# Softmax probabilities split first and turned by a DMA instead of TensorE, in a fused Perceiver block

## What was changed

The scaled probabilities E are split in SBUF before they are turned: ScalarE makes the high half (PH), GpSimd the low half (PL). Both halves of a step, 128 x 1024 16-bit numbers, are turned by one transposing DMA (DT), issued by SyncE, into a ring of four buffers that the product PV reads. The T events on TensorE, ScalarE and VectorE are gone, with their PSUM bank. E has four slots instead of two, and prob, the split probabilities, has two. The scaling on GpSimd is now two operations with a scalar for each partition instead of one with a broadcast operand. The event list ORDER is another one throughout, PV of a step can come an iteration later, the weights' quantization has moved within iteration 1, and the DMA scratch size is set to 1024.

```diff
-BANKED = ("S", "T", "PV", ...
+NE, NP, NT = 4, 2, 4
+BANKED = ("S", "PV", ...
 ORDER = [
-    ("S", 1), ("PV", 0), ("qp", 1, 3), ("CX", 3), ("T", 0), ("EX", 1), ("RC", 1),
...
+    ("PH", 0), ("RB",), ("PL", 0), ("DT", 0), ("q", 3), ("EX", 1), ("out", 3), ("F1a",), ("S", 2), ("RC", 1),
...
+    ("AT", 0, 1), ("S", 12), ("S", 13), ("DT", 8), ("PH", 9), ("PL", 9), ("F4b", 0), ("F4c", 0), ("q", 4),
+    ("DT", 9), ("EX", 12), ("EX", 13), ("PH", 10), ("PL", 10), ("PH", 11), ("PL", 11), ("F4", 1, 0), ("F4", 1, 1),
...
+    ("PL", 13), ("RC", 14), ("q", 5), ("EX", 15), ("RC", 15), ("XB",), ("AX", 1), ("PV", 8), ("PV", 9), ("PV", 10),
...
-        E = sb("E", [P, 2, 2, NK], F32)
-        pT_hi, pT_lo = sb("pT_hi", [P, 2, 2, QH * S], F16), sb("pT_lo", [P, 2, 2, QH * S], F16)
+        E = sb("E", [P, NE, 2, 2, P], F32)
+        prob = sb("prob", [P, NP, 2, 2, 2, P], F16)
+        pT = sb("pT", [P, NT, 2, 2, QH * S], F16)
...
+                    elif k == "DT":
+                        sp.wait_ge(p_low, 16 * i + (e[1] + 1))
+                        sp.sem_inc(sp_passed, 1)
+                        if it.key != 0 or e[1] >= NT:
+                            sp.wait_ge(full, it.pv_full(e[1] - NT))
+                            sp.sem_inc(sp_passed, 1)
+                        sp.dma_start_transpose(pT[:, e[1] % NT].rearrange("p h t (j q) -> p (h t j) q", j=2),
+                                               prob[:, e[1] % NP].rearrange("p h t j k -> p (h t j k)")).then_inc(pT_in[e[1] % NT], 16)
...
-                pool.tensor_tensor(E[:, slot], E[:, slot], rden[:, slot, :].unsqueeze(2).broadcast_to([P, 2, NK]),
-                                   ALU.mult).then_inc(scaled, 1)
+                for j in range(2):
+                    last = pool.tensor_scalar(E[:, slot, :, j, :], E[:, slot, :, j, :], rden[:, slot, j:j + 1], 1.0, ALU.mult, ALU.mult)
+                last.then_inc(scaled, 1)
...
+                    elif k == "PL":
+                        pool.wait_ge(p_high, 16 * i + (e[1] + 1))
+                        pool.tensor_tensor(flat(prob[:, e[1] % NP, 1]), flat(E[:, e[1] % NE]), flat(prob[:, e[1] % NP, 0]),
+                                           ALU.subtract).then_inc(p_low, 1)
...
-                    elif k == "T":
-                        act.activation(pT_hi[:, e[1] % 2], two(bank[:]), ACT.Copy).then_inc(hi_ready, 1)
+                    elif k == "PH":
+                        act.wait_ge(scaled, 16 * i + (e[1] + 1))
+                        if it.key > 0 or e[1] >= NP:
+                            act.wait_ge(*pT_landed(i, e[1] - NP))
+                        act.activation(flat(prob[:, e[1] % NP, 0]), flat(E[:, e[1] % NE]), ACT.Copy).then_inc(p_high, 1)
...
-                    elif k == "T":
-                        low(pT_lo[:, e[1] % 2], two(bank[:]), pT_hi[:, e[1] % 2]).then_inc(moved_d, 1)
...
-                    elif k == "T":
-                        pe.wait_ge(scaled, 16 * i + (s + 1))
-                        for kt in range(2):
-                            for j in range(2):
-                                last = pe.transpose(bank[...], E[:, s % 2, j, kt * P:(kt + 1) * P], ident[:])
                     elif k == "PV":
-                            whole(("T", s))
+                        pe.wait_ge(*pT_landed(i, e[1]))
```

More of the change, by code:

```diff
@@ L38 @@
 NBANK = 8
-BANKED = ("S", "T", "PV", "qp", "q", "lnT", "out", "y", "A2", "Aq", "Ak", "Av", "AS", "AT", "APV",
+NE, NP, NT = 4, 2, 4
+BANKED = ("S", "PV", "qp", "q", "lnT", "out", "y", "A2", "Aq", "Ak", "Av", "AS", "AT", "APV",
           "F2", "F3", "F4", "F5", "F6", "WS")
-PAIRED = ("T", "PV", "qp", "q", "lnT", "out", "A2", "Aq", "Ak", "Av", "AT", "F2")
+PAIRED = ("PV", "qp", "q", "lnT", "out", "A2", "Aq", "Ak", "Av", "AT", "F2")
 ORDER = [
[25 rows of a table removed]
[21 rows of a table added]
 ]
@@ L108 @@
 WEIGHTS = {
[1 row of a table removed]
+    (0, 0): [("WQ", 3), ("LW", 0)],
     (0, 2): [("W", 0), ("LW", 1)], (0, 6): [("W", 1), ("LW", 2)], (0, 10): [("W", 2), ("LW", 3)],
[2 rows of a table removed]
+    (1, 0): [("W", 3)],
+}
+QUANTIZE = {
+    ("F4", 1, 1): [("WS", 3), ("WT", 3), ("WU", 3), ("LW", 4), ("W", 4)],
+    ("F6",): [("WS", 4), ("WT", 4), ("WU", 4)],
 }
@@ L116, with last_pv @@
             ("q", 1), ("qp", 0, 2), ("qp", 0, 3), ("WK", 1), ("WQ", 2), ("S", 0), ("C0", 1), ("EX", 0), ("RC", 0),
-            ("C0", 2), ("qp", 1, 0), ("WK", 2), ("WK", 3)]
+            ("C0", 2), ("qp", 1, 0), ("WK", 2), ("WK", 3), ("C0", 3)]
+STEP = ("S", "EX", "RC", "PH", "PL", "DT", "PV")
+def last_pv(c):
+    k = 4 * c + 3
+    return ("PV", k if ("PV", k) in ORDER else k - STEPS)
 def present(e, i):
@@ L123, in present @@
     k = e[0]
[L124 to L129, removed]
+    if k in STEP:
+        return 0 <= i + e[1] // STEPS < NG
     if k in ("qp", "q"):
@@ L148, in events @@
             out.append(e)
-            if e[0] == "T":
+            if e[0] == "DT":
                 out += WEIGHTS.get((i, e[1]), [])
+        elif i == 1:
+            out += QUANTIZE.get(e, [])
     return out
@@ L224, in thru, with pv_full @@
         return self.before(f, sum(f(x) for x in self.events[:n + 1]))
+    def pv_full(self, k):
+        if ("PV", k) in self.events:
+            return self.thru(n_full, ("PV", k))
+        return self.thru_last(n_full, ("PV", k + STEPS))
     def bank(self, e):
@@ L252, in bank_free @@
         f = n_moved_a if freed_by_act(own) else n_moved_d
-        return f, it.thru(f, release_event(own))
+        return [(f, it.thru(f, release_event(own)))]
     if it.key < 0:
-        return None
+        return []
     found = {}
@@ L262, in bank_free @@
             found.setdefault(f, []).append(sum(f(y) for y in l[l.index(release_event(x)) + 1:]))
[L263 to L266, removed]
+    return [(f, it.before(f, -min(after))) for f, after in found.items()]
 def program(nc, x, ctx_n, ctx_t, wq, wkT, wv, wo, bo, w2q, w2k, w2v, gamma, beta, w1T, w2T, cw, cb, dist, out):
@@ L302, in program @@
         qp_hi, qp_lo = sb("qp_hi", [P, 2, KD, GB, QH, S], F16), sb("qp_lo", [P, 2, KD, GB, QH, S], F16)
-        E = sb("E", [P, 2, 2, NK], F32)
-        nmax, den, rden = sb("nmax", [P, 2, 2], F32), sb("den", [P, 2, 2], F32), sb("rden", [P, 2, 2], F32)
-        pT_hi, pT_lo = sb("pT_hi", [P, 2, 2, QH * S], F16), sb("pT_lo", [P, 2, 2, QH * S], F16)
+        E = sb("E", [P, NE, 2, 2, P], F32)
+        nmax, den, rden = sb("nmax", [P, NE, 2], F32), sb("den", [P, NE, 2], F32), sb("rden", [P, NE, 2], F32)
+        prob = sb("prob", [P, NP, 2, 2, 2, P], F16)
+        pT = sb("pT", [P, NT, 2, 2, QH * S], F16)
         o_hi, o_lo = sb("o_hi", [P, 2, KD * QH, GT], F16), sb("o_lo", [P, 2, KD * QH, GT], F16)
@@ L358, in program @@
         x_in, xn_done, xres_in, xres_b = sem("x_in"), sem("xn_done"), sem("xres_in"), sem("xres_biased")
-        max_done, exp_done, rden_done, scaled = sem("max_done"), sem("exp_done"), sem("rden_done"), sem("scaled")
+        max_done, rden_done, scaled = sem("max_done"), sem("rden_done"), sem("scaled")
+        p_high, p_low, pT_in = sem("p_high"), sem("p_low"), [sem(f"pT_in{n}") for n in range(NT)]
+        sp_passed, pool_passed = sem("sp_passed"), sem("pool_passed")
         st_ready = {c: sem(f"stats_ready{c}") for c in "XAOF"}
@@ L374, in program, with pT_landed @@
         two = lambda t: t.rearrange("p (k t) -> p k t", k=2)
+        def pT_landed(i, k):
+            return pT_in[k % NT], 16 * (STEPS // NT) * i + 16 * (k // NT + 1)
         def iterations(eng, body):
@@ L502, in scale @@
                 pool.wait_ge(rden_done, idx + 1)
-                pool.tensor_tensor(E[:, slot], E[:, slot], rden[:, slot, :].unsqueeze(2).broadcast_to([P, 2, NK]),
-                                   ALU.mult).then_inc(scaled, 1)
+                pool.sem_inc(pool_passed, 1)
+                for j in range(2):
+                    last = pool.tensor_scalar(E[:, slot, :, j, :], E[:, slot, :, j, :], rden[:, slot, j:j + 1], 1.0, ALU.mult, ALU.mult)
+                last.then_inc(scaled, 1)
             def body(it):
@@ L512, in body @@
                     elif k == "RC":
-                        scale(16 * i + e[1], e[1] % 2)
+                        scale(16 * i + e[1], e[1] % NE)
+                    elif k == "PL":
+                        pool.wait_ge(p_high, 16 * i + (e[1] + 1))
+                        flat = lambda t: t.rearrange("p t j k -> p (t j k)")
+                        pool.tensor_tensor(flat(prob[:, e[1] % NP, 1]), flat(E[:, e[1] % NE]), flat(prob[:, e[1] % NP, 0]),
+                                           ALU.subtract).then_inc(p_low, 1)
                     elif k == "CX":
@@ L588, in body @@
                                        ACT.Copy).then_inc(hi_ready, 1)
-                    elif k == "T":
-                        act.activation(pT_hi[:, e[1] % 2], two(bank[:]), ACT.Copy).then_inc(hi_ready, 1)
+                    elif k == "PH":
+                        act.wait_ge(scaled, 16 * i + (e[1] + 1))
```

(46 more changed lines are left out.)

## The program it belongs to

```python
# x: (64, 64, 256), ctx_1024: (64, 256, 256); 16 heads of 64 in the cross-attention
x = x + cross_attention(_layernorm(x), ctx_1024, Wq, Wkv, Wo, bo)
x = x + self_attention_with_distances(_layernorm(x), Wq, Wk, Wv, ln_gamma, ln_beta)
x = x + quantized_ffn(_layernorm(x), w1, conv_w, conv_b, w2)

def cross_attention(x1, x2, Wq, Wkv, Wo, bo):
    q, k, v = split_heads(x1 @ Wq), *split_heads_2(x2 @ Wkv)
    attn = softmax(einsum('bhid,bhjd->bhij', q, k) * 64 ** -0.5)
    out = einsum('bhij,bhjd->bhid', attn, v)
    return merge_heads(out) @ Wo + bo
```

## The kernel as it stood

| | before |
|---|---|
| time, median of 3 (lowest to highest) | 1618.16 us (1616.81 to 1620.47) |
| the profiled execution's own time | 1622.69 us |
| its span in the trace | 1620.9 us |
| TensorE matmul, busy | 1523.8 us (94%) |
| VectorE, busy | 1374.7 us (85%) |
| ScalarE, busy | 1195.2 us (74%) |
| GpSimd, busy | 703.5 us (43%) |
| chain of waits, by engine | PE 89%, DVE 5%, ACT 4%, POOL 2% |
| DMA moved | 61.40 MB, mean 38 GB/s |

### Profiler output for the unedited kernel

One profiled execution on the slowest core, in us unless ns is written; L12 is line 12 of the kernel. 1 busy time (PEld: TensorE's weight loads), 2 busy tenths in 40 slices (PEclk: granted clock), 3 DMA queues, 4 the chain that ended last, 5 costly groups with the idle time before them and its releaser, 6 DMA issues.

```text
span 1620.9 us, 45468 instructions
## 1 busy us (share of the span) xinstructions
PE 1523.8 (94%) x16068; PEld 1318.5 (81%) x16068; DVE 1374.7 (85%) x2719; ACT 1195.2 (74%) x2684; POOL 703.5 (43%) x1134
## 2 busy tenths in 40 slices
PE   3889999999999999999999999999999999999843
PEld 2768788888988888888888888898888889888632
DVE  5768989898998989899898989889898989989564
ACT  4666677878777787878777787877778787877433
POOL 3224372734436272543636263453627354353320
PEclk9999999999999999999999999999999999999876
DMA  6221010101101010110102020110101011000000
GB/s 153 73 72 60 21 54 21 60 21 34 35 15 58 21 60 21 41 40 15 47 21 60 21 60 21 34 31 17 60 21 60 21 34 46 15 28 9 14 14 7
DMA packets 59696, 61.40 MB, mean 38 GB/s; under 512 B 5648, under 2 KB 56976, under 8 KB 59536
## 3 DMA queue, kind: packets, MB, share of 16 engines
q1 hardware_dynamic: 59536, 58.92, 12.5%
HBM read 50.51 MB, written 4.19 MB: 34 GB/s over the span
## 4 chain that ended last, share of the span: by engine, by line
PE 89%; DVE 5%; ACT 4%; POOL 2%; issue 1%; SPq 0%; DMA 0%; DVEq 0%; POOLq 0%; ACTq 0%
PE bank L911 53%; PE bank L981 7%; PE bank L956 7%; PE bank L1007 5%; PE bank L1079 3%; PE bank L1051 3%; PE bank L1097 2%; PE bank L1059 2%; PE bank L1086 2%; PE bank L1069 1%; PE bank L1040 1%; PE bank L1024 1%; PE bank L1092 1%; ACT E L617 1%; PE bank L934 0%
## 5 line engine op out<-in xcount | busy, mean ns | idle before, releaser
L503 POOL TENSOR_TENSOR E<-E,rden 128x512 f32<-128x512 f32 x256 | 265.8, 1041 | 560.5 <-DVE rden L717 560.3
L911 PE MATMUL bank<-pT_hi,c_hi 128*128 128x256 f16 x1024 | 279.7, 273 | 9.9 <-ACT E L617 8.2
L911 PE MATMUL bank<-c_hi,qp_hi 128*128 128x256 f16 x1024 | 281.2, 275 | 3.4 <-DVE qp_lo L696 3.2
L911 PE MATMUL bank<-c_lo,qp_hi 128*128 128x256 f16 x1024 | 281.2, 275 | 0.0
L911 PE MATMUL bank<-c_hi,qp_lo 128*128 128x256 f16 x1024 | 281.1, 275 | 0.0
L911 PE MATMUL bank<-pT_hi,c_lo 128*128 128x256 f16 x1024 | 279.4, 273 | 0.0
L911 PE MATMUL bank<-pT_lo,c_hi 128*128 128x256 f16 x1024 | 279.3, 273 | 0.0
L593 ACT ACTIVATE o_hi<-bank 128x512 f16<-128x512 f32 x256 | 153.4, 600 | 143.2 <-PE bank L911 141.1
L617 ACT ACTIVATE E<-bank,nmax 128x256 f32<-128x256 f32 x512 | 238.7, 481 | 15.7 <-DVE nmax L712 15.4
L590 ACT ACTIVATE pT_hi<-bank 128x512 f16<-128x512 f32 x256 | 152.9, 597 | 105.4 <-PE bank L981 105.3
L696 DVE TENSOR_TENSOR o_lo<-bank,o_hi 128x512 f16<-128x512 f32 x256 | 174.7, 687 | 36.5 <-ACT o_hi L593 33.5
(11 more groups left out here) (183 smaller groups left out, 4127.5 us busy)
## 6 DMA issues: line engine op xcount, KB each, us to landing
cst<-in_ctx_n SPq DMA_DIRECT2D x64, 256.0 KB, 2.8
cst<-in_ctx_t SPq DMA_DIRECT2D x64, 256.0 KB, 3.6
xin<-in_x SPq DMA_DIRECT2D x16, 256.0 KB, 3.4
x<-in_x SPq DMA_DIRECT2D x16, 256.0 KB, 3.2
kd<-k SPq DMA_DIRECT2D x128, 32.0 KB, 2.0
out_dram<-yo SPq DMA_DIRECT2D x16, 256.0 KB, 3.0
sT<-in_wq SPq DMA_DIRECT2D x4, 256.0 KB, 8.3
o_hi<-in_wkT SPq DMA_DIRECT2D x4, 256.0 KB, 5.9
```

Of the source, the lines that this page charges most:

```text
L503: pool.tensor_tensor(E[:, slot], E[:, slot], rden[:, slot, :].unsqueeze(2).broadcast_to([P, 2, NK]), ALU.mult).then_inc(scaled, 1)
L911: last = pe.matmul(o, a, b, start=(k == 0), stop=(k == n - 1))
```

## Timing with the edit

The kernel now needs 1.0% more time.

The changed kernel takes 1632.77 us (median of five; 1627.75 to 1644.36) against 1618.16 us before: ratio 1.0104, 95% interval 1.0059 to 1.0148. It is about 1% slower, where about 6% faster was forecast. The profiled execution spans 1642.5 us; it is the slowest of the five, so numbers from its trace are a little worse than the median.

A forecast was written before the change was run, and what follows sets the result against it. TensorE, busy in all 200 us of both interior stretches, was taken as the bound. From 1618 us, 113 us of removed transposes came off and 20 us for waits, fill and drain were added: 1525 us, range 1495 to 1615.

The forecast's parts named there:

- Removing the transposes saves 113 us on TensorE: Four probability transposes of each step: 0.44 us of TensorE per set, 256 sets, 113 us off the end.
- VectorE, ScalarE and GpSimd keep up, at about 1200, 1195 and 970 us: VectorE loses 175 us of low halves, ScalarE exchanges 153 us of copies, GpSimd gains 266 us; all under 1505 us.
- A transposing DMA takes 4 to 6 us: Transfer turning the probabilities: assumed 4 to 6 us from issue, against 3.6 us for a plain 256 KB load.
- three times a plain load would turn the result round: Two probability buffers: a 10.8 us transfer makes 6.2 us a step, giving 1684 us; chance of slower 0.17.
- 20 us are allowed for waits on the transfer and a longer fill and drain: High halves waiting for the transfer of two steps before, plus longer fill and drain: 20 us added.
- Work taken off TensorE comes off the end, as long as the others keep up: In both interior stretches TensorE is busy all 200 us, so its savings shorten the kernel; the change saves 113 us.
- Fill and drain: Longer fill and drain of the kernel, included in the 20 us allowance without a size of its own.

The follow-up runs named there:

- the last run: Changed kernel with four probability buffers, 64 identity transposes before TensorE's first work and the last weight taken up later: 1535.68 us, ratio 0.9480 to before.

## Review

### Why the prediction was wrong

The main cause: the two probability buffers tie ScalarE to the landing of the transposing DMA of two steps before, and that DMA shares SyncE's queue with eight key copies that take 5.5 us once an iteration. With four buffers and nothing moved in the queue the kernel took 1558.86 us instead of 1632.77, a change of 74 us; with two buffers and the copies left out after iteration 1, 1588.25 us, a change of 44.5 us.

- *Removing the transposes saves 113 us on TensorE.* Right as a size, 7.0 us an iteration. TensorE was busy all of the 92.99 us of an iteration before, and 85.63 us at the full clock in the run with the new waits opened (four buffers, 64 transposes ahead of TensorE's first work, which shift its later code, and the last weight taken up later). That run took 1535.68 us, and 87.73 us an iteration.
- *VectorE, ScalarE and GpSimd keep up, at about 1200, 1195 and 970 us.* Right: they were busy 1248.9, 1178.8 and 975.5 us, none of them near the span. VectorE is 49 us above its forecast, without harm. GpSimd's sum came out by luck: the subtraction took 302.8 us, not 266, and the scaling fell from 265.8 to 236.9 us.
- *A transposing DMA takes 4 to 6 us; three times a plain load would turn the result round.* The DMA was better than assumed, 3.1 us at the median. The result turned round all the same, so the feared way was not the way. (The 0.7 us a step that it added for that case is a little low: 85.95 us over sixteen steps is 5.4 us, and 6.2 less 5.4 is 0.8.)
- *20 us are allowed for waits on the transfer and a longer fill and drain.* This step failed. It saw that each high half waits for the transfer two steps before, but priced the transfer from its issue on, and not the time that it stands in SyncE's queue, 4.4 us in the turn that was followed. In the profiled interior the changed kernel took 92.89 us an iteration against the 85.63 that TensorE needs at the full clock. Of these 7.3 us, 6.1 were idle time of TensorE, 2.4 of them behind the exponentials that the ring holds up and 2.0 at the loop's branch, for which the prediction had no term; 1.2 were a longer busy time, 86.82 against 85.63 us, at a clock that averaged 0.99 and not 1.00. The kernel ended 14.6 us above the time before: about 128 us were given back, not 20.
- *Work taken off TensorE comes off the end, as long as the others keep up.* Too simple. Busy shares did not limit: no engine was full. A ring did: high half, low half, issue, transfer, high half. Shifting TensorE's code with two buffers shows it best: 20.5 us of TensorE's waiting at the branch over ten iterations went away and the time did not move (1636.63 us), because the waits at the ring and for the context's low half grew. With four buffers the same edit brought 1558.86 down to 1546.42 us; 0.43 us an iteration of that lie in the interior, and 7.6 us lie ahead of the loop's first branch and are not the branch's.
- *Fill and drain.* They were in the 20 us too. The changed kernel enters the interior about 20 us late (287.5 against 267.0 us at the first row maximum of the second iteration that has one), in part because VectorE stands 5.78 us waiting for a weight that has only just been asked for. Taking it up later gave 7.6 us with two buffers and 10.7 us with four and the shifted code; much of the rest is the same ring, for with four buffers alone that row maximum comes at 269.9 us.

What stays open: with four buffers the branch held TensorE some 1.8 us in each iteration, and taking that away shortened an iteration by 0.43 us only. The wait for the context's low half, which GpSimd makes, rose in its place, from 3.2 to 11.5 us over ten iterations; nothing was tried on it. Open too is why the 64 transposes ahead of TensorE's first work bring the start forward.

### What to carry to other kernels

Here the work that moved from TensorE to a DMA got, as its latency, not the transfer's 3.1 us alone but its wait in the issuing queue too, 4.4 us in the turn that was followed. So list what the issuing queue does between two such transfers, and give the ring enough buffers to span its longest run, here 5.5 us of small copies. The buffers need room: in these runs it came from leaving out the second norm's shift. When work leaves the engine that was the bound, ask for each ring of buffers whether it can turn in the new, shorter period; busy shares do not answer that. And test a suspected wait twice, with the strongest ring in place and with it opened: with two buffers the wait at the branch could go without any gain, and with four an iteration became 0.43 us shorter. Look also where along the run the gain lies: most of what that edit gave came before the first branch.

### What the runs showed of the hardware

- A transposing DMA of 128 x 1024 16-bit numbers from SBUF to SBUF held SyncE 1.23 us for its issue and landed after 3.1 us (3.0 to 6.4 over 256). A small key copy of 32 KB held the queue some 0.6 us (0.59 at the median), eight of them 5.51 us in the iteration that was followed.
- TensorE's branch back to the loop's head took 0.34 to 0.40 us in the kernel before and 2.21 to 3.80 us in the changed one; with 128 more TensorE instructions ahead of the loop it took 0.33 to 0.39. Where it was fast in these two layouts, a 16 KB packet of the kind "instruction" started 4.3 to 5.6 us ahead of the branch and the next one after the branch was over, 1.1 to 2.5 us after its start; in the changed kernel one started 9.0 to 9.4 us ahead, the next within 1 us of the branch's start, and the branch ended 1.25 to 1.53 us after that one had arrived. Which addresses these packets held the trace does not show.
- Behind an idle time of TensorE of 2.50 us the granted clock was 0.50 from 938.9 to 942.3 us. Without the key copies the three windows between 800 and 1400 us had 1.00 each, against 0.99 with them. The matmuls of an iteration kept TensorE busy 86.82 us in the changed kernel, where the clock averaged 0.99, and 85.63 us in the last run, where it was 1.00.
- GpSimd scaled 128 x 512 numbers in two operations with one scalar for each partition in 2 x 0.48 us, against 1.04 us with the broadcast operand before.
